# Expert numbers packed seven to a word, slot tables indexed in place, loads moved into the routing stage

**Trace summary.** One profiled execution on the slowest core, in us unless ns is written; L12 is line 12 of the kernel. 1 busy time (PEld: TensorE's weight loads), 2 busy tenths in 40 slices (PEclk: granted clock), 3 DMA queues, 4 the chain that ended last, 5 costly groups with the idle time before them and its releaser, 6 DMA issues. The chain is left out here.

```text
span 1074.2 us, 21276 instructions
## 1 busy us (share of the span) xinstructions
PE 841.3 (78%) x5567; PEld 567.8 (53%) x5567; DVE 694.3 (65%) x1842; ACT 406.3 (38%) x1099; POOL 529.5 (49%) x555
## 2 busy tenths in 40 slices
PE   5999986767666676666666674927999997999994
PEld 2444434544344443443443343916878785877882
DVE  4886836776666666667766557684666664666662
ACT  4444431121122112212210001645767674776762
POOL 2200007777777777777777772002444443444442
PEclk9999998985777666777778767557999998999997
DMA  7754454455554545555453335602223331323331
GB/s 224 271 188 177 184 183 134 147 143 148 151 155 143 156 146 152 145 154 152 148 147 107 104 108 173 202 10 67 49 50 49 50 52 32 53 48 51 49 51 20
DMA packets 71835, 128.15 MB, mean 119 GB/s; under 512 B 14262, under 2 KB 46798, under 8 KB 71598
## 3 DMA queue, kind: packets, MB, share of 16 engines
q0 software_dynamic: 29520, 66.19, 25.4%
q1 hardware_dynamic: 27534, 42.96, 11.4%
q10 hardware_dynamic: 14672, 17.63, 5.3%
HBM read 86.80 MB, written 39.94 MB: 118 GB/s over the span
## 5 line engine op out<-in xcount | busy, mean ns | idle before, releaser
L784 POOL DMA_INDIRECT gathered<-y_table,row_idx x391 | 371.0, 949 | 247.5 <-POOLq L232 128.6
L839 PE MATMUL p_sum<-gathered,hot_w 128*128 x830 | 322.7, 536 | 152.1 <-SPq L775 143.7
L839 PEld LDWEIGHTS p_sum<-gathered,hot_w 128*128 128x128 f32 x830 | 195.9, 260 | 274.5 <-issue 246.5
L863 DVE TENSOR_TENSOR acc<-p_sum,acc 128x256 f32 x415 | 176.0, 424 | 166.2 <-PE p_sum L839 159.5
L1355 PE MATMUL p_h<-xe_h,w1h 128*128 128x128 f16 x896 | 175.9, 221 | 9.9 <-issue 6.8
L1355 PE MATMUL p_h<-xe_l,w1h 128*128 128x128 f16 x896 | 175.9, 221 | 0.0
L1355 PE MATMUL p_h<-xe_h,w1l 128*128 128x128 f16 x896 | 175.9, 221 | 0.0
L1366 PE MATMUL p_y<-w,h_h 128*128 x448 | 172.2, 385 | 2.7 <-DVE h_l L1430 2.7
L1264 POOL DMA_INDIRECT rows<-xn_table,read_now x56 | 55.1, 984 | 231.3 <-DMA out<-y,add_now 112.2
L1316 ACT ACTIVATE h<-p_h,params 128x128 f32<-128x128 f32 x448 | 128.2, 369 | 97.8 <-PE p_h L1355 97.8
L849 DVE TENSOR_SCALAR hot_w<-iota_row,dst_rel,weight 128x128 f32<-128x128 f32 x415 | 151.5, 366 | 2.8 <-PEq L232 2.8
(11 more groups left out here) (236 smaller groups left out, 938.0 us busy)
## 6 DMA issues: line engine op xcount, KB each, us to landing
y_table<-ystage SPq DMA_DIRECT2D x48, 512.0 KB, 2.6
x_first<-in_L_ffn_W ACTq DMA_DIRECT2D x64, 256.0 KB, 3.0
gathered<-y_table,row_idx POOLq DMA_INDIRECT x391, 2.8
out<-acc SPq DMA_DIRECT2D x5, 640.0 KB
xn_table<-xn SPq DMA_DIRECT2D x5, 640.0 KB, 3.6
wg<-in_L_gnn_W SPq DMA_DIRECT2D x8, 256.0 KB, 6.4
x_in<-in_x SPq DMA_DIRECT2D x3, 640.0 KB, 4.7
w1h<-in_x SPq DMA_DIRECT2D x1, 1280.0 KB
```

The costliest lines, as they stand in the source:

```text
L784: pool.indirect_dma_start(out=gathered[:, (t + 1) % RING, :], out_offset=None, in_=y_table[:, :], in_offset=bass.IndirectOffsetOnAxis(ap=r ...
L839: pe.matmul(p_sum[p % SUMS][:, 0:D], hot_w[:, p % HOTS, :], gathered[:, ds(need[p % UNROLL] % RING, 1), :].rearrange("p a d -> p (a d)"), ...
L863: V.tensor_tensor(here, p_sum[p % SUMS][:, 0:D], here, ALU.add).then_inc(added, 1)
```

**Timings so far.**

| | before |
|---|---|
| median of three runs | 1077.19 us (1077.15 to 1078.45) |
| profiled execution, own time | 1075.94 us |
| its span in the trace | 1074.2 us |
| PE busy | 841.3 us (78%) |
| VectorE (DVE) busy | 694.3 us (65%) |
| ScalarE (ACT) busy | 406.3 us (38%) |
| GpSimd (POOL) busy | 529.5 us (49%) |

**Reference program.**

```python
logits = xt @ Wr + br
top_p, top_idx = jax.lax.top_k(softmax(logits), 2)
weights = top_p / top_p.sum(axis=-1, keepdims=True)
xe = xn[None] * ln_g[:, None] + ln_b[:, None]
h = gelu(einsum('end,edh->enh', xe, W1) + b1[:, None], approximate=False)
y = einsum('enh,ehd->end', h, W2) + b2[:, None]
out = (weights[:, :, None] * y_of_chosen_experts).sum(axis=1)   # added to x
```

**Change tried.** The expert numbers are packed as three-bit digits, seven to an integer, into eight words. Each engine loads the eight words once, after a semaphore that VectorE raises, and takes the next tile's number out by a shift and a mask in the middle of the present tile. The table of expert numbers is computed by VectorE at the start of the expert stage rather than at the end of routing. Gathers and adds read their indices from a column of the whole slot tables, which are now written as integers, and ScalarE's column copies go. The second biases are loaded during routing into memory of tables that are dead by then; a one-column gelu stands at the end of ScalarE's routing work. The last tile's products down wait for the second half of the hidden values only at their fifth piece. The final wait for the adds goes from GpSimd's queue to SyncE's.

```diff
-                    sp.dma_start(b2_rows[:], a["L0_ffn_b2"].partition_broadcast(P))      # expert stage
+                    sp.dma_start(b2_rows[:], a["L0_ffn_b2"].partition_broadcast(P))      # routing stage
...
+                    nc.scalar.activation(gelu_warm[:], ones[:, 0:1], ACT.Gelu)           # end of routing, ScalarE
...
+            def packs_of(engine):
+                return nc.values_load_multi_w_load_instructions(
+                    packed[0:1, 0:ST // PACK], engines=(engine,), ...)[1]
+            def expert_at(engine, packs, t):
+                if not 0 <= t < ST:
+                    return None
+                return engine.snap((packs[t // PACK] >> (BITS * (t % PACK))) & (NX - 1), min_val=0, max_val=NX - 1)
...
-                            pool.wait_ge(read_set, s + 1)
...
-                                in_offset=bass.IndirectOffsetOnAxis(ap=read_now[:, par:par + 1], axis=0),
+                                in_offset=bass.IndirectOffsetOnAxis(ap=slot_read[:, s:s + 1], axis=0),
...
-                            pool.wait_ge(add_set, s + 1)
...
-                                out=out[:, :], out_offset=bass.IndirectOffsetOnAxis(ap=add_now[:, par:par + 1], axis=0),
+                                out=out[:, :], out_offset=bass.IndirectOffsetOnAxis(ap=slot_add[:, s:s + 1], axis=0),
...
-                        set_read(s + 2, half + 1, par)                                   # ScalarE
-                        set_add(s - 2, half - 1, par)
...
                             up(s, par, expert, hc)                                       # TensorE
+                            if hc == HC - 3:
+                                after = expert_at(pe, packs, s + 1)
                             if exists(s - 1):
                                 down(s - 1, 1 - par, before, hc)
...
+                    pe.wait_ge(packs_ready, 1)
+                    packs = packs_of(ENG.PE)
+                    before, expert = None, expert_at(pe, packs, 0)
                     turn(0, 0, 0)
                     for s in range(ST):
-                        if s % SU == 0:
-                            experts = slot_experts(ENG.PE, s, 1, 0)
-                        tick(s, s // 2, s % 2, experts[s % SU], experts[s % SU + 1])
-                    last = experts_of(ENG.PE, ST - 1, 1)
-                    pe.wait_ge(h_ready, 2 * ST)
+                        after = tick(s, s // 2, s % 2, before, expert)
+                        before, expert = expert, after
                     for hc in range(HC):
-                        down(ST - 1, (ST - 1) % 2, last[0], hc)
+                        if hc == HALF:
+                            pe.wait_ge(h_ready, 2 * ST)
+                        down(ST - 1, (ST - 1) % 2, before, hc)
...
+                    link(dve, V.tensor_tensor(ended[:], ...))                            # VectorE, expert stage
+                    link(dve, V.tensor_reduce(expert_f[:], ended[:], AX.X, ALU.add))
+                    link(dve, V.tensor_scalar(expert_c[:], expert_f[:], float(NX - 1), None, ALU.min))
+                    digits = expert_c[:].rearrange("p (g k) -> p g k", k=PACK)
+                    link(dve, V.tensor_copy(packed_f[:], digits[:, :, PACK - 1]))
+                    for k in range(PACK - 2, -1, -1):
+                        link(dve, V.scalar_tensor_tensor(packed_f[:], packed_f[:], float(NX), digits[:, :, k], ALU.mult, ALU.add))
+                    V.tensor_copy(packed[:], packed_f[:]).then_inc(packs_ready, 1)
...
+                        then = expert_at(dve, packs, s + 2)                              # in VectorE's tick
```

More of the change, by code:

```diff
@@ L119, in inverse_of_root @@
             link(dve, nc.vector.reciprocal(result[:], root[:]))
-        dst_rel = sb("dst_rel", [P, PW], F32)
-        weight = sb("weight", [P, PW], F32)
-        row_idx = sb("row_idx", [P, EC * P], U32)
+        pair_table = sb("pair_table", [P, 4 * PW + EC * P], F32)
+        dst_rel, weight = pair_table[:, 0:PW], pair_table[:, PW:2 * PW]
+        tile_need, blk = (pair_table[:, n * PW:(n + 1) * PW].bitcast(I32) for n in (2, 3))
+        row_idx = pair_table[:, 4 * PW:4 * PW + EC * P].bitcast(U32)
         RING = 32
-        tile_need = sb("tile_need", [P, PW], I32)
-        blk = sb("blk", [P, PW], I32)
         w1h = sb("w1h", [P, KC * NX, H], F16)
@@ L891, in build @@
         logits = sb("logits", [P, NT, NX], F32)
-        slot_read = sb("slot_read", [P, ST], F32)
-        slot_add = sb("slot_add", [P, ST], F32)
-        tile_expert = sb("tile_expert", [P, ST], I32)
+        slot_read = sb("slot_read", [P, ST], U32)
+        slot_add = sb("slot_add", [P, ST], U32)
+        end_e = sb("end_e", [P, NX], F32)
+        iota_slot = sb("iota_slot", [P, ST], F32)
+        assert NX * D <= 4 * PW + EC * P
+        b2_rows = pair_table[:, 0:NX * D].rearrange("p (e d) -> p e d", d=D)
+        PACK, BITS = 7, 3
+        assert ST % PACK == 0 and NX == 1 << BITS and BITS * PACK <= 24
+        packed = sb("packed", [P, ST // PACK], I32)
         b2_loaded = sem("b2_loaded")
@@ L906, in build @@
             shift, stretch = arr("shift", [2, TG]), arr("stretch", [NT])
-            iota_e, iota_slot, trash = arr("iota_e", [NX]), arr("iota_slot", [ST]), arr("trash", [1])
+            iota_e, trash = arr("iota_e", [NX]), arr("trash", [1])
             later_h, ones_h = arr("later_h", [P], F16), arr("ones_h", [P], F16)
@@ L917, in build @@
             chosen = arr("chosen", [NX, NT], F16)
-            rounded, tiles_f, end_e, begin_e = (arr(n, [NX]) for n in ("rounded", "tiles_f", "end_e", "begin_e"))
+            rounded, tiles_f, begin_e = (arr(n, [NX]) for n in ("rounded", "tiles_f", "begin_e"))
             where = arr("where", [2, NT])
             scaled, slot_no, slot_tile, slot_row = (arr(n, [2, NT]) for n in ("scaled", "slot_no", "slot_tile", "slot_row"))
-            expert_f, expert_c = arr("expert_f", [ST]), arr("expert_c", [ST])
+            gelu_warm = arr("gelu_warm", [1])
             x_in_f = x_in[:].rearrange("p b t d -> p (b t d)")
@@ L924, in build @@
             assert N // 2 + P < 2048
-            ended = x_in_f[:, 0:ST * NX].rearrange("p (s e) -> p s e", e=NX)
-            FREE, LN = ST * NX, NT * NX
+            FREE, LN = 0, NT * NX
             lower_than, cand = (x_in_f[:, FREE + n * LN:FREE + (n + 1) * LN].rearrange("p (t e) -> p t e", e=NX) for n in (0, 1))
@@ L970, in _ @@
                                          ).then_inc(xn_stored[(g - 1) % 2], 16)
+                    sp.dma_start(b2_rows[:], a["L0_ffn_b2"].partition_broadcast(P)).then_inc(b2_loaded, 16)
                     sp.dma_start(out[NT * P:N + P, :], acc[0:N + P - NT * P, NT, :]).then_inc(x1_stored, 16)
@@ L1192, in _ @@
                             V.tensor_tensor(gate, both, rest, ALU.add).then_inc(gate_ready, 1)
[L1193 to L1197, removed]
                     dve.wait_ge(hots_used, 2 * NG)
@@ L1207, in build @@
             HALF = HC // 2
-            SU = 28
             rows = sb("rows", [P, 2, D + NX], F32, s5)
-            b2_rows = sb("b2_rows", [P, NX, D], F32, s5)
+            ended, expert_f, expert_c, packed_f = (sb(n, shape, F32, s5) for n, shape in (
+                ("ended", [P, ST, NX]), ("expert_f", [P, ST]), ("expert_c", [P, ST]), ("packed_f", [P, ST // PACK])))
+            packs_ready = sem("packs_ready")
             gate_now = sb("gate_now", [P, 4], F32, s5)
@@ L1221, in build @@
             y = sb("y", [P, 2, D], F32, s5)
-            read_now = sb("read_now", [P, 2], U32, s5)
-            add_now = sb("add_now", [P, 2], U32, s5)
             p_x = ps("p_x", s5)
@@ L1226, in build @@
             p_y = [ps(f"p_y5{k}", s5) for k in range(2)]
-            read_set, add_set, issue_clear = sem("read_set"), sem("add_set"), sem("issue_clear")
+            issue_clear = sem("issue_clear")
             rows_in = [sem("slot_rows_in0"), sem("slot_rows_in1")]
@@ L1235, in build @@
             w2_f = w2[:].rearrange("p a q i d -> p (a q i d)")
-            def experts_of(engine, lo, n):
+            def packs_of(engine):
                 return nc.values_load_multi_w_load_instructions(
-                    tile_expert[0:1, ds(lo, n)], engines=(engine,), min_val=0, max_val=NX - 1,
-                    skip_runtime_bounds_check_because="clamped on chip")[1]
+                    packed[0:1, 0:ST // PACK], engines=(engine,), min_val=0, max_val=(1 << (BITS * PACK)) - 1,
+                    skip_runtime_bounds_check_because="digits clamped on chip")[1]
+            def expert_at(engine, packs, t):
+                if not 0 <= t < ST:
+                    return None
+                return engine.snap((packs[t // PACK] >> (BITS * (t % PACK))) & (NX - 1), min_val=0, max_val=NX - 1)
             def exists(s):
                 return not isinstance(s, int) or 0 <= s < ST
[L1245 to L1249, removed]
             with nc.Block() as block:
@@ L1253, in _ @@
                 def _(sp):
```

(45 more changed lines are left out.)

**Effect.** The kernel now needs 1.0% less time.

| | before | after |
|---|---|---|
| median | 1077.17 us (four runs) | 1065.06 us (four runs, 1064.63 to 1067.4) |
| ratio, with its 95% interval | | 0.9898 (0.9885 to 0.9911) |
| profiled execution, its span | 1074.2 us | 1062.9 us |

What follows compares the result with a forecast made beforehand. TensorE was taken to set the pace in the expert stage. 1077.2 - 9.0 - 1.5 - 1.0 - 2.5 = 1063.2, with 0.8 us allowed for shift and mask; predicted 1064 us, between 1058 and 1071.5.

Steps and rivals of the forecast that it cites:

- The stop, minus 9.0: At tile 28: without reloading 29 numbers, TensorE's 6.81 us standstill and 2.2 us at half clock go, minus 9.0 us.
- The start, minus 1.5: Before tile 0: without ScalarE's copy ahead of the first gather and biases sharing the channels, 1.5 us less.
- Tile 1, minus 1.0: At tile 1: the 0.96 us wait for a split behind the 1.28 us gelu table load goes, minus 1.0 us.
- The last tile, minus 2.5: At the end: half of the last eight products down fit in TensorE's 2.47 us wait, minus 2.5 us.
- The digits, plus 0.8: Each tile, three queues: shift and mask mostly hidden as TensorE's queue runs ahead; 0.8 us allowed in all.
- The strongest way to the other side: All 55 tiles: unhidden extraction drains TensorE, two times 0.235 us each, 25.8 us, time 1089; slower by over 0.2%: 0.07.

**Why the prediction was right in its sum, and where two terms failed.**

The main cause of the 12.1 us is the stop of TensorE at tile 28 that is gone: tiles 27 to 30 take 17.09 us and not 25.66. With the numbers read from a plain table again on all three engines, the rest as changed, the stop came back (6.83 us, and 25.84 us for those tiles), and the kernel took 1068.03 us, 0.9935 of the kernel before and not 0.9898.

**The stop, minus 9.0: right in size, 8.6 measured.** The prediction read it as the cost of loading 29 numbers, with the slow clock behind it. That load took 7.12 us, but not because of its length: 28 numbers from the table's first word took 1.88 us on the same engine. It started at word 27. From word 24, with 32 numbers, it took 2.13 us, the stop shrank to 1.78 us, the clock did not fall, and the kernel took 1060.88 us against 1068.03. So without any digits, three words in the start of TensorE's and VectorE's loads were worth 7.15 us; on the kernel before, that shift alone was not timed. The Trainium skill, "SBUF — State Buffer", section "Operand start alignment", tells where an operand may start and says that its rule is about legality, not speed; the 7.1 against 2.1 us are this case's. Why word 27 is slow was not tried. Of other starts the records have two: 28 numbers from word 28 took ScalarE 1.72 us, and one number from word 55 took VectorE 0.31 us, as one from word 0 did.

**The start, minus 1.5: right, 1.4.** From the last product of routing to the first of tile 0 it went from 9.78 to 8.35 us; routing itself ended 0.4 us later in the profiled execution, so the spans show 1.0. Without ScalarE's copy the first gather was issued 2.05 us after that last product and not 2.67, and with the biases loaded earlier the rows had landed 2.75 us after the issue and not 4.24. The prediction held that VectorE's packing of the words in that wait forbids more, and so it was: TensorE loaded the packed words until 0.51 us after the rows had landed, and turned them 0.57 us after it. With the numbers read from a plain table on all engines it turned them 0.13 us after the landing.

**Tile 1, minus 1.0: right in size, in part by luck.** The prediction took the wait of 0.96 us, behind the load of the gelu table, for the gain. The wait stayed at 0.84. The gelu began 3.39 us after the first product and not 4.58, but TensorE came earlier too: tile 0's products took 4.8 us and not 5.7, since the clock rose sooner. Both sides moved by about one microsecond. Why the clock rose sooner was not tried.

**The last tile, minus 2.5: 3.0 in the products, the size by luck.** The prediction took the whole wait of 2.47 us for the gain, as half of the last products would be done within it. They are done within it, but half of them takes only 1.47 us, TensorE still waits 1.11 us, and the wait shrinks by 1.4. Another 1.5 us come from the clock, which the prediction did not count here: before, it fell to half about a microsecond after the wait, and the last 16 products took 4.45 us; now it does not fall, and they take twice 1.47.

The step also left out what follows. The last add now waited for the one before it, plus 0.6 us. And the final waits had moved from GpSimd's queue to SyncE's, minus 1.7: with them put back alone, the time from the last add's issue to the end was 10.31 us and not 8.66. GpSimd's closing drain of some 6 us began behind the landing of the last add before and ended 6.4 us after it; it overlaps with that add now and ends 4.6 us after the landing.

**The digits, plus 0.8: mis-sized; they cost 5.3 us in the tiles.** The step that failed is "I expect TensorE's queue to run ahead enough to hide them". A tile takes 5.65 us with the digits and 5.55 without, and 0.098 us times 54 tiles is 5.3 us. Against the kernel before, whose tiles took 5.57 to 5.59 us, 3.4 us are left; the some 0.03 us between those and 5.55 come from other parts of the change, and from which was not tried. With TensorE alone freed of the digits a tile took 5.556 us and the kernel 1061.44 us, 0.9870 of the kernel before; with ScalarE alone freed, 5.651 us and 1064.49 us, 0.9914 of it.

In the records TensorE's queue has 24 fused and about 16 single register operations for a tile's addresses, whose starts mostly lie 0.112 to 0.124 us apart. By an estimate from these numbers, 40 of them are about 4.7 of the tile's 5.55 us, semaphore waits not counted, so little lead was there to spend. Each lasts only 0.032 to 0.046 us in its record: the Trainium skill, "Perfetto Trace Analysis", section "Sequencer-only Instruction (DRAIN, etc)", says that the profile holds only the execution and leaves out fetch, wait and the push of the semaphore, and the records fit that. Nor did the shift and mask stand in the middle of the tile as the source has them: their records carry the line of the next tile's first product, behind that tile's wait.

The strongest way to the other side had the right mechanism, a queue that can't hide the digits, at 0.47 us a tile where 0.10 was measured. By the two profiled executions the change gave 11.3 us where the prediction's terms give 13.2. The digits cost 2.6 us more than allowed (3.4 for 0.8), and the stop and the start gave 0.9 less; the last tile gave 0.5 more, and the close, which was left out, 1.1. That 1064 us came out at 1065.06 is therefore in part luck: errors of both signs.

**What to carry to other kernels.**

Before a register load in the pace-setting engine's queue is designed away, look at the word where it starts: 29 numbers from word 27 took 7.1 us, 32 from word 24 took 2.1. Count the register operations that the products' addresses cost in TensorE's queue. Where they fill most of the tile's time, as 40 of them did here, two more are paid although the engine is called busy all the time, and the number of products in a long window shows it. Look at the clock behind each stop of TensorE before pricing the stop: here the 2.47 us wait at the end had another 1.5 us behind it. Look for a final wait that stands ahead of something slow in its queue: moved to another queue it gave 1.7 us here.

**What the runs showed of the hardware that was not expected.**

- A load of register values from on-chip memory takes TensorE 0.07 us for each number from word 0 or 24 (28 in 1.88 us, 32 in 2.13) and 0.25 from word 27 (29 in 7.12); VectorE likewise (32 in 2.10, 29 in 6.70). ScalarE took 1.72 us for 28 from word 28.
- GpSimd's closing drain took 6.1 us where it began after all its transfers had landed (two kernels). Where no wait stood between them, it ended 6.6 to 6.9 us after the last issue was done (six kernels).
- Stops of TensorE of 1.1 us (after the change) and 1.8 us (1.78 and 1.77, in two kernels) left the granted clock at 2.4 GHz. One of 6.8 us brought it to 1.2 GHz for the work after it, in two kernels (6.81 and 6.83), and after the stop of 2.47 us at the end of the kernel before it fell to 1.2 GHz about a microsecond into the work that followed.
